# Score maxima: a twelve-column turn, its chain on GpSimd and its copy on ScalarE

**Profiler page.** How to read it: one execution, slowest core, us unless ns; L and a number is a source line. 1 busy time by engine, 2 the same in 40 slices (tenths; PEclk the granted TensorE clock), 3 DMA queues, 4 the chain that set the end, 5 groups by cost and what they waited for, 6 DMA issues and landing times.

```text
span 632.9 us, 12434 instructions
## 1 busy us (share of the span) xinstructions
PE 580.1 (92%) x4195; PEld 362.5 (57%) x4222; DVE 486.8 (77%) x1174; ACT 327.5 (52%) x587; POOL 177.4 (28%) x162
## 2 busy tenths in 40 slices
PE   2877999999999999899999988888989999999996
PEld 1434544444444445699999963435436666566554
DVE  6789989999989898555555578765779899976465
ACT  2842467575767667555555558664141652263224
POOL 2450000000134342033333320000005687588500
PEclk9888899999999999999999999998799999999999
DMA  7935726060714080221111124205000322331232
GB/s 190 252 119 200 240 69 209 2 207 4 189 53 108 32 239 19 46 53 46 46 50 46 30 79 140 69 14 171 0 13 34 72 66 74 92 110 41 75 100 66
DMA packets 55755, 58.00 MB, mean 92 GB/s; under 512 B 8794, under 2 KB 39546, under 8 KB 55658
## 3 DMA queue, kind: packets, MB, share of 16 engines
q1 hardware_dynamic: 51386, 50.56, 28.4%
q0 software_dynamic: 4320, 6.81, 3.4%
HBM read 41.96 MB, written 18.85 MB: 96 GB/s over the span
## 4 chain that ended last, share of the span: by engine, by line
PE 71%; DVE 17%; ACT 3%; issue 3%; DMA 1%; POOL 1%; SPq 1%; another core or an unknown queue 0%; DVEq 0%; ACTq 0%; PEldq 0%; POOLq 0%
PE banks L1635 11%; PE banks L1780 8%; PE banks L1723 7%; PE banks L1701 7%; PE banks L1912 7%; PE banks L1647 6%; PE banks L1901 5%; PE banks L1898 4%; PE banks L1963 4%; DVE banks L1185 3%; DVE mpart L1188 2%; PE banks L1595 2%; PE banks L1704 2%; ACT arena L754 1%; POOL rows_a L572 1%
## 5 line engine op out<-in xcount | busy, mean ns | idle before, releaser
L754 ACT ACTIVATE arena<-banks 128x512 f32<-128x512 f32 (+1 forms) x304 | 156.3, 585 | 95.5 <-PE banks L1704 53.8
L1723 PE MATMUL banks<-arena 96*128 96x512 bf16 (+3 forms) x384 | 118.3, 339 | 6.0 <-DVE mpart L1185 2.1
L1701 PE MATMUL banks<-arena 128*128 128x512 bf16 (+3 forms) x358 | 106.1, 326 | 5.8 <-ACT arena L754 3.0
L1188 DVE TENSOR_REDUCE mpart<-banks 128x1 f32<-128x512 f32 x128 | 86.1, 685 | 9.4 <-PE banks L1723 8.8
L1185 DVE CUSTOM_DVE_ANT_0 banks<-banks,arena 128x512 f32<-128x512 f32 (+1 forms) x128 | 79.1, 636 | 8.2 <-PE banks L1723 5.3
L1635 PE MATMUL banks<-arena 128*128 128x128 f32 x624 | 76.3, 275 | 1.0 <-ACT arena L695 1.0
L1635 PEld LDWEIGHTS banks<-arena 128*128 128x128 f32 x624 | 72.8, 192 | 1.5 <-ACT arena L695 1.5
L1780 PE MATMUL banks<-arena 128*9 128x512 f32 (+3 forms) x768 | 70.7, 487 | 0.0
L1701 PEld LDWEIGHTS banks<-arena 128*128 128x128 bf16 x384 | 37.8, 99 | 52.3 <-issue 25.6
L797 ACT ACTIVATE arena<-banks 125x512 f32<-125x512 f32 (+2 forms) x48 | 28.5, 595 | 71.3 <-PE banks L1898 46.3
L601 POOL DMA_INDIRECT results<-arena x39 | 37.5, 961 | 88.5 <-DVE arena L1079 88.5
(11 more groups left out here) (293 smaller groups left out, 909.8 us busy)
## 6 DMA issues: line engine op xcount, KB each, us to landing
k_parts<-arena SPq DMA_DIRECT2D x6, 768.0 KB, 7.6
arena<-in_L_ffn_experts_w_dram SPq DMA_DIRECT2D x2, 2048.0 KB, 10.5
arena<-results SPq DMA_DIRECT2D x8, 512.0 KB, 7.3
arena<-k_parts SPq DMA_DIRECT2D x7, 576.0 KB
arena<-q_parts SPq DMA_DIRECT2D x28, 144.0 KB
arena<-in_L_ffn_w_kernel_dram SPq DMA_DIRECT2D x8, 344.0 KB
slots<-in_pad_rows_dram SPq DMA_DIRECT2D x1, 2535.0 KB, 12.2
arena<-slots SPq DMA_DIRECT2D x39, 65.0 KB, 1.9
```

What stands on the lines that cost most here:

```text
L754: act.activation(Pr[:, r % 4, heads[0]:heads[-1] + 1, 0:n], ring_e[e % 3][:, 0:len(heads) * n].rearrange("p (j c) -> p j c", j=len(heads)) ...
L1188: ins = dve.tensor_reduce(part, ps[:, 0:n], AX_X, ALU.max)
L1701: ins = pe.matmul(ring_e[e % 3][:, at * n:at * n + n], QK[:, slot, j, 1, P * kt:P * kt + P], QK[:, slot, j, 0, q:q + n], start=True, stop= ...
L1723: ins = pe.matmul(ps[:, at * n:at * n + n], QK[0:TALL, slot, j, 0, P * i:P * i + P], QK[0:TALL, slot, j, 1, 512 * half:512 * half + n], st ...
```

**Timings so far.**

| what | value |
|---|---|
| time, median of 3 runs | 636.89 us (636.42 to 638.6) |
| span of the profiled execution | 632.9 us |
| TensorE matmuls busy (PE) | 580.1 us, 92% |
| VectorE busy (DVE) | 486.8 us, 77% |
| ScalarE busy (ACT) | 327.5 us, 52% |
| GpSimd busy (POOL) | 177.4 us, 28% |
| chain that ended last, by engine | PE 71%, DVE 17%, ACT 3%, issue 3% |
| mean granted TensorE clock | 0.977 |

**Computes.**

```python
score = jnp.einsum('bhqd,bhkd->bhqk', Q, K) / jnp.sqrt(jnp.asarray(D_K, x.dtype))
score = score + mask
score = score - jnp.max(score, axis=-1, keepdims=True)
score = jnp.exp(score)
score = score / jnp.sum(score, axis=-1, keepdims=True)
out = jnp.einsum('bhqk,bhkd->bhqd', score, V)
```

**Patch.** A turn of the maxima of a half now takes twelve columns (three parts of four heads) by one matmul for each tile of 128 queries, instead of one matmul for each head and tile. The twelve rows go to their place by one DMA instead of four. For every half but the first, VectorE only makes the negated maximum; GpSimd makes the three parts in four operations, and ScalarE copies the turned rows from PSUM. `maxrow` then stands 6 units behind its `negmax`. GpSimd now walks the plan too, with its row scatters and the experts' scatters in it. A table says which semaphore frees each unit of the ring. TensorE does not wait for its own turn of the outputs before it signals it. The masks (`upper_b`, `tail_mask`) are unchanged.

```diff
@@ -103,7 +103,7 @@
-OPENING, LEAD, ROW_DELAY = 22, 40, 3
+OPENING, LEAD, ROW_DELAY, POOL_DELAY = 22, 40, 3, 6
@@ -124,7 +124,7 @@
                 for step in max_steps(g, i):
                     count(step)
             steps.append(("negmax", g, half))
-            due.append([ROW_DELAY, ("maxrow", g, half)])
+            due.append([ROW_DELAY if g + half == 0 else POOL_DELAY, ("maxrow", g, half)])
     for d in due:
         steps += [("pad",)] * d[0] + [d[1]]
     return steps
@@ -208,6 +208,28 @@
 
 
 PLANS = all_plans()
+RING_STEPS = ("p1", "logits", "counts", "maxrow", "turn", "attn_turn", "attn_out", "x_turn", "places1", "logits1")
+
+
+def ring_tables():
+
+
+    frees, unit_of, reads_before, reads = [], {}, {}, 0
+    for k in range(-1, NG + 1):
+        for step in PLANS[k]:
+            if step[0] in RING_STEPS:
+                unit_of[step] = len(frees)
+            if step[0] == "maxrow":
+                frees.append(("mrow_ready", 2 * step[1] + step[2] + 1))
+            elif step[0] in RING_STEPS:
+                reads += 1
+                frees.append(("m_free", reads))
+            elif step[0] in ("negmax", "experts0"):
+                reads_before[step] = reads
+    return frees, unit_of, reads_before, reads
+
+
+FREES, UNIT_OF, READS_BEFORE, READS = ring_tables()
 
 
 def build(nc, x, WQ, WK, WV, WO, gate, w1, w2, w3, WomT, b_om, log_scale, gamma, beta, W1T, b1, W2T, b2,
@@ -274,7 +296,7 @@
-        MP = region(24832, 1024, BF16).rearrange("p (s m c) -> p s m c", s=2, m=32)
+        MP = region(24832, 2 * QT * 3 * HG // 2, BF16).rearrange("p (s i c) -> p s i c", s=2, i=QT)
@@ -474,9 +496,8 @@
                     sp.wait_ge(Z["rows_in"], 16 * 9)
                 for half in range(2):
                     sp.wait_ge(Z["mrow_ready"], 2 * g + half + 1)
-                    for j in range(HG):
-                        sp.dma_start(QK[TALL:TALL + 3, g % 3, j, 0, 512 * half:512 * half + 512],
-                                     mrow[32 * j:32 * j + 3, g % 2, 512 * half:512 * half + 512]).then_inc(mrow_in[half], 16)
+                    sp.dma_start(QK[TALL:TALL + 3, g % 3, :, 0, 512 * half:512 * half + 512],
+                                 mrow[0:3 * HG, g % 2, 512 * half:512 * half + 512]).then_inc(mrow_in[half], 16)
                     if (g, half) == (EXPERTS_AT[0] + 1, 0):
                         load_results()
                     elif (g, half) == (0, 0):
@@ -585,26 +607,52 @@
                 pool.tensor_tensor(part[:, 2, :], rem1[:, s, :], part[:, 1, :], ALU.subtract).then_inc(Z["rem1_done"], 1)
 
             for s in (0, 2):
+                if s == 2:
+                    pool.wait_ge(Z["mp_ready"], 1)
                 second_part(s)
                 second_part(s + 1)
                 third_part(s)
                 third_part(s + 1)
-
-            pool.wait_ge(Z["pads_in"], 16)
-            pool.wait_ge(Z["routed"], 1)
-            pool.wait_ge(Z["rows_ready"], 16)
-            scatter_rows()
 
             def scatter_results(c, j):
                 pool.wait_ge(Z["y_done"], j + 1)
                 pool.nop(nofuse=True)
                 pool.indirect_dma_start(ys[0], bass.IndirectOffsetOnAxis(ap=yb0[:, c, ID_META:ROW].bitcast(I32), axis=0),
                                         yb0[:, c, 0:D], None).then_inc(yb_out[c], 16)
-            with pool.Fori(0, NB0 // YB0) as i:
-                for c in range(YB0):
-                    scatter_results(c, YB0 * i + c)
-            for j in range(NB0 // YB0 * YB0, NB0):
-                scatter_results(j % YB0, j)
+            def experts0():
+                with pool.Fori(0, NB0 // YB0) as i:
+                    for c in range(YB0):
+                        scatter_results(c, YB0 * i + c)
+                for j in range(NB0 // YB0 * YB0, NB0):
+                    scatter_results(j % YB0, j)
+
+            def negated(g, half):
+
+                tiles, at = slice(4 * half, 4 * half + 4), 2 * g + half
+                mp = MP[:, g % 2, tiles, :].rearrange("p i (a j) -> p j i a", j=HG)
+                top, low = (msm[:, i, :].rearrange("p (j i) -> p j i", j=HG)[:, :, tiles] for i in range(2))
+                pool.wait_ge(Z["top_done"], at)
+                pool.tensor_copy(mp[:, :, :, 0], top).then_inc(Z["mp_op"], 1)
+                pool.wait_ge(Z["mp_op"], 3 * at - 2)
+                pool.tensor_tensor(low, top, mp[:, :, :, 0], ALU.subtract).then_inc(Z["mp_op"], 1)
+                pool.wait_ge(Z["mp_op"], 3 * at - 1)
+                pool.tensor_copy(mp[:, :, :, 1], low).then_inc(Z["mp_op"], 1)
+                pool.wait_ge(Z["mp_op"], 3 * at)
+                pool.tensor_tensor(mp[:, :, :, 2], low, mp[:, :, :, 1], ALU.subtract).then_inc(Z["mp_ready"], 1)
+
+            e = 0
+            moved = 0
+            for k in range(-1, NG + 1):
+                for step in PLANS[k]:
+                    if step[0] == "exp":
+                        e += 1
+                        while moved < 2 * NT and SCATTER_AT + SCATTER_EVERY * moved <= e:
+                            scatter_row(moved)
+                            moved += 1
+                    elif step[0] == "negmax" and step[1:] != (0, 0):
+                        negated(*step[1:])
+                    elif step[0] == "experts0":
+                        experts0()
 
             pool.wait_ge(Z["pads1_in"], 32)
             pool.wait_ge(Z["pv_done"], NG * NS)
@@ -742,9 +790,16 @@
 
             act.wait_ge(qk_store[0], 64)
             e = 0
-            for k in range(NG + 1):
+            for k in range(-1, NG + 1):
                 for step in PLANS[k]:
-                    if step[0] == "exp":
+                    if step[0] == "maxrow" and step[1:] != (0, 0):
+                        _, g, half = step
+                        unit = UNIT_OF[step]
+                        act.wait_ge(Z["m_ready"], unit + 1)
+                        if g >= 2:
+                            act.wait_ge(mrow_in[half], 16 * (g - 1))
+                        act.copy(mrow[0:3 * HG, g % 2, 512 * half:512 * half + 512], ring_m[unit % 4][0:3 * HG, :]).then_inc(Z["mrow_ready"], 1)
+                    elif step[0] == "exp":
                         _, stage, heads = step
                         half, kt = STAGES[stage]
                         r, n = NS * k + stage, 512 - max(0, P * kt - 512 * half)
@@ -1209,29 +1264,30 @@
                     elif step[0] == "negmax":
                         _, g, half = step
                         tiles = slice(4 * half, 4 * half + 4)
-                        mp = MP[:, g % 2, :, :].rearrange("p (j i) c -> p j i c", j=HG)[:, :, tiles, :]
+                        mp = MP[:, g % 2, tiles, :].rearrange("p i (a j) -> p j i a", j=HG)
                         top, low = (msm[:, i, :].rearrange("p (j i) -> p j i", j=HG)[:, :, tiles] for i in range(2))
-                        dve.wait_ge(Z["m_free"], unit)
+                        dve.wait_ge(Z["m_free"], READS_BEFORE[step])
+                        if (g, half) != (0, 0):
+                            if g > 0:
+                                dve.wait_ge(Z["mp_ready"], 2 * g + half - 1)
+                            dve.tensor_reduce(top, mpart[:, :, :].rearrange("p (j i) h -> p j i h", j=HG)[:, :, tiles, :], AX_X, ALU.max,
+                                              negate=True).then_inc(Z["top_done"], 1)
+                            continue
                         link(dve.tensor_reduce(top, mpart[:, :, :].rearrange("p (j i) h -> p j i h", j=HG)[:, :, tiles, :], AX_X, ALU.max))
                         link(dve.tensor_scalar(mp[:, :, :, 0], top, -1.0, None, ALU.mult))
                         link(dve.scalar_tensor_tensor(low, top, -1.0, mp[:, :, :, 0], ALU.mult, ALU.subtract))
                         link(dve.tensor_copy(mp[:, :, :, 1], low))
                         dve.tensor_tensor(mp[:, :, :, 2], low, mp[:, :, :, 1], ALU.subtract).then_inc(Z["mp_ready"], 1)
                     elif step[0] == "maxrow":
-                        _, g, half = step
-                        ps = unit_ready()
-                        if g >= 2:
-                            dve.wait_ge(mrow_in[half], 64 * (g - 1))
-                        dve.tensor_copy(mrow[:, g % 2, 512 * half:512 * half + 512], ps).then_inc(Z["mrow_ready"], 1)
-                        dve.wait_ge(Z["mrow_ready"], 2 * g + half + 1)
-                        dve.sem_inc(Z["m_free"], 1)
+                        if step[1:] == (0, 0):
+                            dve.tensor_copy(mrow[0:3 * HG, 0, 0:512], unit_ready()[0:3 * HG, :]).then_inc(Z["mrow_ready"], 1)
                         unit += 1
                     elif step[0] == "turn":
 
                         _, g, half = step
                         b, hq = divmod(g, H // HG)
                         ps = unit_ready().rearrange("p (n j c) -> p n j c", n=4, j=HG)
-                        dve.wait_ge(Z["m_free"], unit)
+                        dve.wait_ge(Z["m_free"], FREES[unit][1] - 1)
```

(36 more changed lines are left out.)

**Effect.** New time over old: 0.976, so faster.

The changed kernel takes 621.72 us (620.78 to 623.57, four runs) against 637.49 us for the kernel before on the same chip: a ratio of 0.976, 95% interval 0.9738 to 0.9781. It is faster by 15.8 us, twice the 8 us that were forecast.

The account below looks back on a forecast made before the run. VectorE and TensorE were taken as nearly full in attention, with TensorE soon the limit. From 637 us, 7 for VectorE's relief and 2 for the self-wait came off and 1 for ScalarE's copies was added: 629 us, range 619 to 639.

Parts of the forecast that it names:

- VectorE's relief: Attention halves but the first: some 1.7 us less VectorE work each, 25 us in all, of which 7 us counted as gain.
- the self-wait: TensorE's wait for its own output turns: removing it was counted as a 2 us gain.
- ScalarE's copies: Fifteen copies of turned rows moved to ScalarE, about 0.68 us each, 10 us; charged 1 us for later exponentials.
- TensorE's idle share of 4%: Over some 200 us of attention before the experts, TensorE idles 8 us, which limits what relieving VectorE can gain.
- The new transfer ... counts for nothing: Turned rows' transfer, one in place of four: has a lead of 40 units, so no gain was counted.
- GpSimd as idle but for scatters: In the attention stretch GpSimd was taken to do nothing but scatters.
- 3.7 us of TensorE's idle time at eight places: Idle time placed behind the output turns, for TensorE's own issue; 2 us of gain counted without the self-wait.
- The strongest way to slower: GpSimd's four operations take near 1 us each, TensorE stalls about 1 us at fifteen turns, near 650 us; slower: 0.14.

**Why the prediction was right on the direction and short on the size.**

The change was forecast to gain 8 us (7 from VectorE's relief, 2 from the self-wait, less 1 for ScalarE's copies), to 629 us in a range of 619 to 639; it gained 15.8, to 621.72 us. The main causes of the measured outcome, largest first: VectorE's relief (some 6.4 us), a later start of GpSimd's part operations in the opening (some 4.2 us) and TensorE's wait for its own output turns, which the change takes out (1.9 to 2.4 us). The first and the last were foreseen, the second was not. Ratios below are to the kernel before.

- **VectorE's relief, forecast at 7 us: the direction and the limit right, the size met partly by luck.** With the split of the maxima and the copy of the turned rows given back to VectorE and the old delay restored, all else as changed, the kernel took 627.52 us, ratio 0.9861 against 0.976: 1.0 point of 637.5 us, where the two intervals leave 0.4 to 1.6 points. Executions at the same mean clock, 0.979, differ as much (627.0 against 620.78 and 621.12 us). Between the first and the twelfth output copy VectorE lost 13.0 us of work (158.7 to 145.7 us busy) and the stretch shortened by only 2.6 us (170.7 to 168.1), since TensorE was busy 169.4 of those 170.7 us. That TensorE takes over as the limit was the right reason. But the forecast spread the 7 us over the whole attention stretch by TensorE's idle share of 4%, and that share was too large: the trace it was read from lacks some of TensorE's matmuls (4195 beside 4222 weight loads). In the kernel before with only GpSimd's later start, whose trace has 4221 beside 4222, TensorE was idle 2.8 of the same 100 us, from 80 to 180 us, and 3.7 of the 174.9 us between the first and the twelfth copy, and the idle time of the self-wait, for which the forecast counted another 2 us, is part of that. The profiled execution of the kernel with the work given back is 6.8 us longer than the changed kernel's, and what is not in those 2.6 us stands mostly at the ends: 2.8 us from first exponential to first output copy, where the granted clock of 0.50 also lasted longer (13.6 us in place of 10.2 after 42 us), and 1.4 us between the fourteenth and the last copy, where the second layer's norm chain runs on VectorE too.

- **"The new transfer ... counts for nothing": wrong in the opening.** The forecast put it at nothing because the rows are made 40 units ahead. This lead does not exist yet at the first exponential, which waits for the first rows. With one transfer SyncE issued them in 0.80 us in place of 2.80, and from the end of VectorE's copy of the first rows to the first exponential the traces show 4.02 us in each of the five measured kernels with one transfer and 4.86 to 4.87 in each of the three with four: 0.85 us.

- **The step left out: GpSimd's order in the opening.** The forecast read GpSimd as idle but for scatters and passed over the line that lets its later part operations wait for the first maxima. Put into the kernel before by itself, that line took it from 637.91 to 633.98 us, ratio 0.9934 (0.991 to 0.9957). Three of VectorE's operations of 16 columns had taken 0.40, 1.06 and 1.09 us beside GpSimd's of 128x512, and took 0.18 to 0.20 without them, while TensorE waited 3.27 us for their result and then 1.31. Only about 2 us of the 4 are seen at the first exponential. The rest goes with the granted clock: the median of the mean clocks was 0.976 over its seven executions and 0.969 over the twelve of the kernel before that were timed beside them, and at one and the same mean clock the line gained some 2 to 3 us (635.37 against 637.18 to 639.25 us at 0.972, 636.63 against 639.51 at 0.967). Whether the line brings the higher clock is not shown.

- **The self-wait, forecast at 2 us: the size met, by luck, from the wrong row.** Put back into the changed kernel it cost 2.4 us by the ratios (625.29 us; the intervals just overlap), taken out of the kernel before it gained 1.9 us (635.5 us). It works on TensorE's path, and so it counts whether VectorE is loaded or not. But the forecast took the 2 us from 3.7 us of TensorE's idle time at eight places, which it placed behind the output turns. That time stands in front of their matmuls and is not the self-wait's: with the wait alone taken out of the kernel before it still is 3.7 us at eight places. Behind the turns, where the wait stands, TensorE's next matmul started 0.15 us after the end of a turn's last one with the wait, and 0.16 us before that end without it, as the turn at 94 to 95 us of the changed kernel shows with and without.

- **ScalarE's copies, charged at 1 us: not seen.** They take 0.56 us each and ScalarE still is idle 47.9 of 168.1 us between the first and the twelfth output copy; no run took them alone. With the delay of six units the copy even had to leave VectorE's order: with that delay kept and only the copy put back on VectorE the kernel took 630.5 us, because the last half's copy then stood behind the norm chain and TensorE waited 3.8 us for its transfer.

- **The strongest way to slower did not come.** It took GpSimd's operations at near 1 us from those of 128x512; at 16 columns they take 0.25 to 0.30 us in the mean, four of them 1.3 us from VectorE's maximum on in all halves but the last, and the turn came 2.3 us or more after them in all but the first and the last of GpSimd's halves. In the last half the four took 2.9 us, beside VectorE's operations on SBUF, and TensorE's turn waited 0.3 us for them, the only such wait.

Relief, GpSimd's start and self-wait make 13.0 of the 15.3 us that the ratio gives. What is left, some 2 us, was not taken apart by runs: the one transfer, which the traces put at 0.85 us, the turn by four matmuls in place of sixteen, and VectorE's own wait behind its copy, which the change takes out. Some of it stands between the first and the twelfth output copy: without the self-wait the kernel before took 172.7 us there, and the changed kernel with split and copy on VectorE 170.7.

Part of the 15.8 us goes with the clock. In the four executions of the changed kernel the mean granted clock was 0.976 to 0.979; in 25 later ones of the kernel before, on two chips, its median was 0.969, and the fastest of these, at 0.977, took 634.73 us, 11 to 12 us more than the changed kernel at 0.976 and 0.977 (622.32 and 623.57). By this estimate some 4 of the 15.8 us are the clock's, and they are inside the figures above; how they fall to the single causes was not isolated.

The Trainium skill, in "Perfetto Trace Analysis", section "Optimizing Scalar/DVE Operations", says that work may be moved from a saturated VectorE to ScalarE or GpSimd, but that GpSimd shares a port with VectorE so that this might not help. Here it helped: the split on GpSimd and the copy on ScalarE together gained some 6.4 us. The split alone shows as 0.9 us between the first and the twelfth output copy (170.7 to 169.8 us, both with the copy on VectorE and the delay of six).

**What to carry to other kernels.**

When two engines are both near full, relief of one is worth little more than what the other has idle (here 2.6 us, where the trace showed 1.3 us of idle time), plus what the first costs alone at the ends of the stretch; read those ends for themselves. Check whether an idle time stands in front of or behind the instruction that it is listed at. Look at the first use of a prefetched value, where its lead does not exist yet: a small chain there can be held up by an idle-looking engine. When work moves to another engine, its place in that engine's order moves too, and a delay that suits one engine can put it behind a long chain on another.

**What the runs showed of the hardware.**

Two small VectorE operations on SBUF took 1.06 and 1.09 us in place of 0.18 and 0.20, five to six times as long, while GpSimd ran tensor_tensor of 128x512 on SBUF, but VectorE's reductions from PSUM beside the same GpSimd operations kept their 0.68 us. With GpSimd's operations moved behind them, and nothing else changed, the small ones took 0.18 and 0.20 us again. It works the other way too: GpSimd's four small operations took 0.61 to 0.69 us each, in place of 0.25 to 0.30, while VectorE multiplied and added 128x512 tiles in SBUF, as the timeline of the kernel after shows at 381 us:

```profile
381.51 0.69 DVE L1179 TENSOR_TENSOR arena<-arena 128x512 f32<-128x512 f32 x1
381.65 0.67 POOL L635 CAST arena<-msm 128x16 bf16<-128x16 f32 x1 [22.13 <-DVE msm L1273]
...
382.23 0.69 DVE L1180 TENSOR_TENSOR arena<-arena 128x512 f32<-128x512 f32 x1
382.40 0.61 POOL L637 TENSOR_TENSOR msm<-msm,arena 128x16 f32<-128x16 f32 x1
```

The Trainium skill, "SBUF — State Buffer", section "Who interferes with whom", says that VectorE and GpSimd share one pair of ports as an exclusive lock, and that a VectorE instruction with at most one SBUF input, outside the two-port modes, stays clear of it. The traces agree on both: 1.06 us for one with two SBUF inputs, 0.68 us for the reductions from PSUM. The cast that took 1.09 us and the operation that took 0.40 in place of 0.20 have one SBUF input; whether they ran in a two-port mode no trace here shows.

In a wait of TensorE of 4.75 us, in the kernel with split and copy on VectorE and the delay of six, the granted clock fell to 0.50 and stayed there for 6.8 us; wait and clock together cost 5.4 us between the fourteenth and the last output copy, against the same kernel with a delay of three (30.4 to 25.0 us).
